# Attention: exponentials in two halves over three banks, maxima of 1024 columns over two pairs of banks

**Trace summary.** The page is one execution under the profiler, slowest core; times in us unless marked ns, Lnnn a source line. Parts: engine busy times, 40 slices in busy tenths (PEclk is TensorE's granted clock), DMA queues, the critical chain, the costliest instruction groups (busy, mean ns, idle before and its releaser), DMA issues. The chain is left out here.

```text
span 1483.5 us, 23729 instructions
## 1 busy us (share of the span) xinstructions
PE 1214.9 (82%) x7664; PEld 669.9 (45%) x7664; DVE 798.4 (54%) x1747; ACT 667.7 (45%) x935; POOL 298.5 (20%) x476
## 2 busy tenths in 40 slices
PE   4748999999995699947455799999999997399993
PEld 3332333333355588821223133333334567288882
DVE  2747888888854100046475788888884113500003
ACT  3513666666662233226043266666667322043430
POOL 4450011111000344320027001100110100234431
PEclk9976999999996799978678599999999997599997
DMA  6040111111001466410213011111100002256655
GB/s 101 18 143 22 32 30 31 29 32 32 22 2 43 139 194 184 156 48 4 60 43 141 30 33 34 33 32 31 29 27 1 33 0 85 91 153 200 200 182 162
DMA packets 66851, 106.24 MB, mean 72 GB/s; under 512 B 20124, under 2 KB 40228, under 8 KB 66532
## 3 DMA queue, kind: packets, MB, share of 16 engines
q1 hardware_dynamic: 59572, 90.94, 20.3%
q0 software_dynamic: 7040, 13.90, 3.5%
q10 hardware_dynamic: 176, 0.59, 0.1%
HBM read 82.43 MB, written 22.68 MB: 71 GB/s over the span
## 5 line engine op out<-in xcount | busy, mean ns | idle before, releaser
L668 DVE TENSOR_REDUCE arena<-PS 128x1 f32<-128x512 f32 x768 | 491.2, 684 | 108.0 <-PE PS L534 105.1
L614 ACT ACTIVATE arena<-PS 128x1024 f32<-128x1024 f32 x384 | 391.2, 1023 | 184.6 <-PE PS L544 183.4
L534 PE MATMUL PS<-arena 96*128 96x512 bf16 x768 | 305.2, 407 | 65.6 <-DMA arena<-qparts 26.3
L544 PE MATMUL PS<-arena 99*128 99x512 bf16 x768 | 232.3, 385 | 3.0 <-ACT arena L614 1.5
L556 PE MATMUL PS<-arena 128*32 128x256 f32 x3072 | 207.1, 387 | 0.1
L534 PEld LDWEIGHTS PS<-arena 96*128 96x128 bf16 x768 | 72.6, 98 | 295.7 <-DVE arena L668 203.9
L1075 DVE TENSOR_TENSOR arena<-PS,arena 128x384 f32<-128x384 f32 x34 | 19.0, 558 | 304.3 <-PE PS L1016 304.3
L1016 PE MATMUL PS<-arena 128*128 128x192 f32 x816 | 141.6, 330 | 1.6 <-DVE arena L1075 1.6
L1016 PEld LDWEIGHTS PS<-arena 128*128 128x128 f32 x816 | 131.7, 190 | 12.8 <-issue 12.8
L556 PEld LDWEIGHTS PS<-arena 128*32 128x32 f32 x3072 | 80.5, 109 | 116.3 <-ACT arena L614 56.8
L635 POOL TENSOR_TENSOR arena<-arena,ones 128x8 bf16<-128x8 f32 x48 | 9.7, 202 | 575.7 <-DVE arena L673 575.7
(11 more groups left out here) (169 smaller groups left out, 1137.6 us busy)
## 6 DMA issues: line engine op xcount, KB each, us to landing
arena<-in_moe_w SPq DMA_DIRECT2D x68, 576.0 KB, 4.0
kparts<-arena SPq DMA_DIRECT2D x24, 192.0 KB
qparts<-arena SPq DMA_DIRECT2D x24, 192.0 KB
arena<-kparts SPq DMA_DIRECT2D x48, 96.0 KB
arena<-qparts SPq DMA_DIRECT2D x48, 96.0 KB
arena<-yrows SPq DMA_DIRECT2D x12, 384.0 KB, 5.7
arena<-in_moe_b SPq DMA_DIRECT2D x34, 96.0 KB, 4.4
arena<-kparts SPq DMA_DIRECT2D x48, 64.0 KB
```

What stands on the lines that cost most here:

```text
L534: pe.matmul(PS[:, SQ_BANK[x % 2][half], :], KQ[1][s][0:KA, qb * P:(qb + 1) * P], KQ[0][s][0:KA, half * 512:(half + 1) * 512], start=True, ...
L544: last = pe.matmul(PS[:, 2 + 2 * (x % 2) + half, :], KQ[0][s][:, kb * P:(kb + 1) * P], KQ[1][s][:, half * 512:(half + 1) * 512], start=Tru ...
L614: act.activation(PR[:, x % 8, :].rearrange("p (a b) -> p a b", a=2), PS[:, 2 + 2 * (x % 2):4 + 2 * (x % 2), :], ACT.Exp).then_inc(sem("k_t ...
L668: v.tensor_reduce(MH[:, s, qb, half:half + 1], PS[:, SQ_BANK[x % 2][half], :], AX, ALU.max).then_inc(sem("max_part"), 1)
```

**Timings so far.**

- time, median of 3 runs: 1478.86 us (1477.9 to 1490.93)
- the profiled execution: time: 1485.61 us
- its span: 1483.5 us
- its mean granted TensorE clock: 0.903
- TensorE busy: 1214.9 us, 82%
- VectorE busy: 798.4 us, 54%
- ScalarE busy: 667.7 us, 45%
- GpSimd busy: 298.5 us, 20%
- exponentials (line 614): 384 operations, from 130.0 us to 1141.9 us
- maxima (line 668): 768 operations, from 107.7 us to 1127.7 us

**Computes.**

```python
z = jnp.einsum('bqhd,bkhd->bhqk', q * scale, k)
a = jax.nn.softmax(z, axis=-1)
o = jnp.einsum('bhqk,bkhd->bqhd', a, v)
return jnp.einsum('bqhd,hde->bqe', o, Wo) + bo
```

**Modification.** Maxima: one reduction reads 1024 columns in two neighbouring banks, and there are two such pairs, banks 0 and 1 and banks 5 and 6. The array of half maxima and the reduction that merged it are gone. Exponentials: one operation for each half of 512 columns, and the halves rotate over banks 2, 3 and 4. The number 64 is no multiple of three, so the last slot of each 64 is bank 3, and `sk_slot` finds how far back the same bank was last used. The order of TensorE changes: each half for the exponentials is issued by itself, both halves for the maxima stand ahead of `values`, and `values` waits for each half of the exponentials by itself. The other waits are renumbered.

```diff
@@ -171,7 +171,6 @@
         VC = at([P, NH, 8, HD], F32, 0)
         VS = at([P, 4, 8, VW], F32)
         KQ = [[at([KM, S], BF16) for _ in range(4)] for _ in range(2)]
-        MH = at([P, 4, 8, 2], F32)
         MX = at([P, 4, 8], F32)
         MR = at([P, 4, 8], F32)
         MS = at([P, 4, 32], BF16)
@@ -502,7 +501,12 @@
 
         NV = 8 * NH
         ALEAD, BLEAD = 16, 2
-        SQ_BANK, SQ_BACK = ((0, 1), (6, 1)), ((4, 2), (4, 2))
+        SQ_BANK = (0, 5)
+        SK_BANK = [2 + n % 3 for n in range(63)] + [3]
+
+        def sk_slot(x, half):
+            n = (2 * x + half) % 64
+            return SK_BANK[n], next(back for back in range(1, 64) if SK_BANK[(n - back) % 64] == SK_BANK[n])
 
         def steps(eng, body):
 
@@ -528,22 +532,23 @@
                 s, qb = x // 8 % 4, x % 8
                 if x % 8 == 0 and half == 0:
                     pe.wait_ge(sem(f"kq_{s}"), 96 * i + 96 * (x // 32 + 1))
-                n, back = 2 * x + half, SQ_BACK[x % 2][half]
+                if half == 0 and not (isinstance(i, int) and 32 * i + x < 2):
+                    pe.wait_ge(sem("max_part"), 32 * i + x - 1)
+                last = pe.matmul(PS[:, SQ_BANK[x % 2] + half, :], KQ[1][s][0:KA, qb * P:(qb + 1) * P],
+                                 KQ[0][s][0:KA, half * 512:(half + 1) * 512], start=True, stop=True)
+                if half == 1:
+                    last.then_inc(sem("sq_done"), 1)
+
+            def scores_k(i, x, half):
+                s, kb = x // 8 % 4, x % 8
+                if kb == 0 and half == 0:
+                    pe.wait_ge(sem(f"mrow_{s}"), 64 * i + 64 * (x // 32 + 1))
+                n = 2 * x + half
+                bank, back = sk_slot(x, half)
                 if not (isinstance(i, int) and 64 * i + n < back):
-                    pe.wait_ge(sem("max_part"), 64 * i + n - back + 1)
-                pe.matmul(PS[:, SQ_BANK[x % 2][half], :], KQ[1][s][0:KA, qb * P:(qb + 1) * P],
-                          KQ[0][s][0:KA, half * 512:(half + 1) * 512], start=True, stop=True).then_inc(sem("sq_done"), 1)
-
-            def scores_k(i, x):
-                s, kb = x // 8 % 4, x % 8
-                if kb == 0:
-                    pe.wait_ge(sem(f"mrow_{s}"), 64 * i + 64 * (x // 32 + 1))
-                if not (isinstance(i, int) and 32 * i + x < 2):
-                    pe.wait_ge(sem("k_taken"), 32 * i + x - 1)
-                for half in range(2):
-                    last = pe.matmul(PS[:, 2 + 2 * (x % 2) + half, :], KQ[0][s][:, kb * P:(kb + 1) * P],
-                                     KQ[1][s][:, half * 512:(half + 1) * 512], start=True, stop=True)
-                last.then_inc(sem("sk_done"), 1)
+                    pe.wait_ge(sem("k_taken"), 64 * i + n - back + 1)
+                pe.matmul(PS[:, bank, :], KQ[0][s][:, kb * P:(kb + 1) * P], KQ[1][s][:, half * 512:(half + 1) * 512],
+                          start=True, stop=True).then_inc(sem("sk_done"), 1)
 
             def values(i, x):
                 s, kb = x // 8, x % 8
@@ -551,8 +556,9 @@
                     pe.wait_ge(sem("vs_ready"), 4 * i + s + 1)
                     if not (isinstance(i, int) and 4 * i + s < 1):
                         pe.wait_ge(sem("o_evac"), 4 * i + s)
-                pe.wait_ge(sem("k_taken"), 32 * i + x + 1)
                 for j in range(4):
+                    if j % 2 == 0:
+                        pe.wait_ge(sem("k_taken"), 64 * i + 2 * x + 1 + j // 2)
                     last = pe.matmul(PS[VW * j:VW * (j + 1), 7, 0:S // 4], VS[:, s, kb, :], PR[:, x % 8, j * (S // 4):(j + 1) * (S // 4)],
                                      start=kb == 0, stop=kb == 7)
                 last.then_inc(sem("pv_done"), 1)
@@ -563,30 +569,32 @@
                 for half in range(2):
                     scores_q(0, a, half)
                 if a >= ALEAD - BLEAD:
-                    scores_k(0, a - (ALEAD - BLEAD))
+                    for half in range(2 if a < ALEAD - 1 else 1):
+                        scores_k(0, a - (ALEAD - BLEAD), half)
 
             def body(i, v0):
                 for x in range(0, 32, 2):
                     more_k = v0 is None or v0 + x + BLEAD < NV
                     more_q = v0 is None or v0 + x + ALEAD < NV
-                    if more_k:
-                        scores_k(i, x + BLEAD)
+                    scores_k(i, x + 1, 1)
                     if more_q:
                         scores_q(i, x + ALEAD, 0)
                         scores_q(i, x + ALEAD, 1)
                     if more_k:
-                        scores_k(i, x + BLEAD + 1)
+                        scores_k(i, x + BLEAD, 0)
+                        scores_k(i, x + BLEAD, 1)
                     if more_q:
                         scores_q(i, x + ALEAD + 1, 0)
+                        scores_q(i, x + ALEAD + 1, 1)
+                    if more_k:
+                        scores_k(i, x + BLEAD + 1, 0)
                     values(i, x)
                     values(i, x + 1)
-                    if more_q:
-                        scores_q(i, x + ALEAD + 1, 1)
 
             steps(pe, body)
 
-            pe.wait_ge(sem("max_part"), 2 * NV)
-            pe.wait_ge(sem("k_taken"), NV)
+            pe.wait_ge(sem("max_part"), NV)
+            pe.wait_ge(sem("k_taken"), 2 * NV)
             pe.wait_ge(sem("norm_done"), NH // 2)
             for j in range(4):
                 turn_cx(pe, j)
@@ -608,11 +616,11 @@
 
             def body(i, v0):
                 for x in range(32):
-                    act.wait_ge(sem("sk_done"), 32 * i + x + 1)
                     if not (isinstance(i, int) and 32 * i + x < 8):
                         act.wait_ge(sem("pv_done"), 32 * i + x - 7)
-                    act.activation(PR[:, x % 8, :].rearrange("p (a b) -> p a b", a=2),
-                                   PS[:, 2 + 2 * (x % 2):4 + 2 * (x % 2), :], ACT.Exp).then_inc(sem("k_taken"), 1)
+                    for half in range(2):
+                        act.wait_ge(sem("sk_done"), 64 * i + 2 * x + half + 1)
+                        act.activation(PR[:, x % 8, half * 512:(half + 1) * 512], PS[:, sk_slot(x, half)[0], :], ACT.Exp).then_inc(sem("k_taken"), 1)
                     if x % 8 == 1:
                         evac(i, x // 8 - 1)
 
@@ -628,7 +636,7 @@
             def split_max(i, h):
                 s = h % 4
                 c = Chain(pool, sem("max_split"), 12 * i + 3 * h)
-                pool.wait_ge(sem("max_whole"), 4 * i + h + 1)
+                pool.wait_ge(sem("max_part"), 32 * i + 8 * (h + 1))
                 if not (isinstance(i, int) and 4 * i + h < 4):
                     pool.wait_ge(sem("max_turned"), 4 * i + h - 3)
                 m = [MS[:, s, 8 * n:8 * n + 8] for n in range(3)]
@@ -663,14 +671,11 @@
         def attn_dve(v, l):
             def reduce_max(i, x):
                 s, qb = x // 8 % 4, x % 8
-                for half in range(2):
-                    v.wait_ge(sem("sq_done"), 64 * i + 2 * x + half + 1)
-                    v.tensor_reduce(MH[:, s, qb, half:half + 1], PS[:, SQ_BANK[x % 2][half], :], AX, ALU.max).then_inc(sem("max_part"), 1)
-                if qb == 7:
-                    v.wait_ge(sem("max_part"), 64 * i + 2 * x + 2)
-                    if not (isinstance(i, int) and 32 * i + x < 32):
-                        v.wait_ge(sem("max_parts"), 4 * i + x // 8 - 3)
-                    v.tensor_reduce(MX[:, s, :], MH[:, s, :, :], AX, ALU.max).then_inc(sem("max_whole"), 1)
+                if qb == 0 and not (isinstance(i, int) and 32 * i + x < 32):
+                    v.wait_ge(sem("max_parts"), 4 * i + x // 8 - 3)
+                v.wait_ge(sem("sq_done"), 32 * i + x + 1)
+                v.tensor_reduce(MX[:, s, qb:qb + 1], PS[:, SQ_BANK[x % 2]:SQ_BANK[x % 2] + 2, :].rearrange("p a b -> p (a b)"), AX, ALU.max)\
+                 .then_inc(sem("max_part"), 1)
 
             def turn_max(i, h):
                 v.wait_ge(sem("max_parts"), 4 * i + h + 1)
@@ -746,7 +751,7 @@
             with sp.Fori(0, NH // 4 - 1) as i:
                 for h in range(1, 5):
                     max_row(i, h)
-                    sp.wait_ge(sem("sk_done"), 32 * i + 8 * h)
+                    sp.wait_ge(sem("sk_done"), 64 * i + 16 * h)
                     load(i, h + 3)
             for h in range(1, 4):
                 max_row(NH // 4 - 1, h)
```

More of the change, by code:

```diff
@@ L52 @@
     "counted", "slot_onehot", "slots_placed", "tokens_ready", "rows_stored", "y_loaded0", "y_loaded1", "y_loaded2", "y_loaded3", "combined",
-    "tile_experts", "xt_evac", "tile_turned", "y_evac", "bo_added", "cxT_ready", "cx_turned", "k_taken", "max_whole", "exp_router", "kq_0", "kq_1", "kq_2", "kq_3", "ln_done", "ln_dve", "ln_root", "ln_scaled", "ln_turned",
+    "tile_experts", "xt_evac", "tile_turned", "y_evac", "bo_added", "cxT_ready", "cx_turned", "k_taken", "exp_router", "kq_0", "kq_1", "kq_2", "kq_3", "ln_done", "ln_dve", "ln_root", "ln_scaled", "ln_turned",
```

**Outcome.** The kernel now needs 3.8% less time.

The changed kernel took 1426.64 us (median of 4 runs, 1425.52 to 1428.36), the kernel before 1481.23 us beside it (4 runs). The ratio is 0.9622, with a 95% interval of 0.9574 to 0.967: faster by about 55 us. The profiled execution's span went from 1483.5 to 1426.5 us, at the same mean granted clock of 0.903.

The account below looks back on a forecast made before the run. TensorE, waiting for bank 1, was taken to bound steady attention; 42 us over 384 blocks and about 1.5 us for each layer's lead made 45 us, giving 1434 us, range 1412 to 1464 in 8 of 10 cases.

Parts of the forecast that it names:

- What bounds the kernel: Steady attention: TensorE is nearest its limit, 2.86 us own work in a 3.15 us pair, 0.29 us waiting for bank 1.
- The sum: A pair falls from 3.15 to 2.92 to 2.98 us; 42 us over 384 blocks plus the leads, 45 us in all.
- The lead: Each layer's lead of 16 blocks, where VectorE sets the pace: about 1.5 us shorter.
- The merged maxima: VectorE: two operations of 684 ns become one of about 1.21 us, gaining about 0.1 us a block; the small reduction goes.
- The exponentials: ScalarE: two halves take 1.19 us, about 2.5 us a pair, below TensorE's 2.86; with three banks TensorE should seldom wait.
- The strongest way to the other side: After the values VectorE starves while ScalarE holds back one of three banks: pair 3.25 us, 1498 us; slower overall 0.05.

**Why the prediction was right.**

**The main cause** is the fourth PSUM bank for the scores from which VectorE takes the maxima. Before, the second halves of all these scores shared one bank, bank 1, and TensorE stood about 0.3 us in every pair of blocks until VectorE had read it. (A pair of blocks is one round of TensorE's order; a head has four, a layer 96.) With the exponentials in halves over three banks, and the maxima in two operations in the order of before, the kernel took 1514.85 us with three banks for the maxima and 1419.38 us with four. Nothing else differs between the two. Against the kernel before (1483.75 us beside it) the second of them gains 64 us; the rest of the 95 us makes up for what the exponentials' new order had cost with three banks.

**What bounds the kernel.** The prediction said TensorE, held by bank 1. Right: most pairs of blocks took 3.15 us before, with a gap of about 0.3 us inside two neighbouring matmuls, and 2.84 us after with no gap; TensorE's own work in one was estimated at 2.86 us.

The Trainium skill, "Perfetto Trace Analysis", § Optimization Strategy, says that one gap that keeps coming back on the engine that should be full can mean too little SBUF or PSUM for the next tile. The trace agrees: the 0.3 us came back in pair after pair and went with one more bank.

**The sum.** The prediction let a pair fall from 3.15 us to between 2.92 and 2.98, which it took as 0.11 us a block or 42 us over 384 blocks, and added 3 us for the two leads: 1434 us. Measured were 48.5 us in the steady part, 0.126 us a block, and 5.8 us in the leads: 1426.64 us. The pair of after came out inside the range: three of the four pairs of a head take 2.84 us and the fourth about 3.21, behind VectorE's small operations for the head, which gives (3 x 2.84 + 3.21) / 4 = 2.93. What was mis-sized is the pair of before. The 3.15 us were read off one pair and stood for all, but there too the fourth pair is longer, 3.47 us, and the mean is (3 x 3.15 + 3.47) / 4 = 3.23. So a full pair gained 0.30 us. That the mean over the layer is only (302.4 - 277.8) / 96 = 0.26 us comes mostly from the last blocks of a layer, told of under the exponentials.

**The lead**, the time from a layer's first maximum to its first exponential. It was predicted to be 1.5 us shorter for each layer, since VectorE's operation gets shorter. It became 2.9 us shorter, and mostly for another reason: this term of the prediction had the wrong cause. With two operations over four banks the lead is already 19.7 us, against 21.9 with two over three, and 19.4 merged, so that the merged operation brought 0.3 us of it. In the lead too TensorE had been waiting for VectorE to free a bank, 0.36 us block after block in the kernel before:

```profile
113.20 1.03 PE L534 MATMUL PS<-arena 96*128 96x512 bf16 x2 [0.36 <-DVE arena L668]
```

The granted clock in the lead was 0.50 before and after, so it has no part in the difference.

**The merged maxima.** The prediction had VectorE gain about 0.1 us a block from one operation of 1024 columns. The size was about right, but it brought the kernel nothing and probably cost a little: with two operations over four banks the kernel took 1420.4 us, with the merged one 1426.64. One merged operation takes 1215 ns, and two in a row 2.35 us, 1.18 each. Of the operations of 512 columns, recorded with 680 ns, four in a row take 2.62 us with the second halves in the order of before, 1.31 us a block, and six in a row take 3.68 in the new order, 1.23 us a block, as neighbouring operations overlap. The saving is 0.05 to 0.13 us a block on an engine that isn't the limit. In return the merged operation hands back no bank before its end. In the changed kernel TensorE's pair stretches by 0.37 us once a head, behind VectorE's small operations; with two operations over four banks the same pair mostly takes 2.91 to 3.13 us, 0.07 to 0.29 more than the others. The two times come from different series, and the intervals of their ratios (0.9574 to 0.967, and 0.9558 to 0.9605) overlap, so the 6 us are likely and not certain. The traces agree with their sign: 277.8 us of attention in each layer merged, 273.7 in the first layer in two.

VectorE's timeline of the changed kernel, two merged maxima behind the small operations of a head:

```profile
324.83 0.43 DVE L699 STREAM_TRANSPOSE arena<-arena 128x256 f32<-128x256 f32 x1
...
325.85 2.35 DVE L677 TENSOR_REDUCE arena<-PS 128x1 f32<-128x1024 f32 x2
```

And that of the kernel with two operations over four banks, both halves ahead of the values:

```profile
321.70 3.68 DVE L676 TENSOR_REDUCE arena<-PS 128x1 f32<-128x512 f32 x6
```

TensorE's timeline of the changed kernel just behind those two merged maxima shows the stretched pair, 325.67 to 328.88: between the matmuls of 326.40 and those of 327.13 lie 0.73 us, where two of 512 columns need 0.44.

```profile
325.67 0.39 PE L550 MATMUL PS<-arena 99*128 99x512 bf16 x1
325.89 0.60 PE L537 MATMUL PS<-arena 96*128 96x512 bf16 x2
326.40 0.60 PE L550 MATMUL PS<-arena 99*128 99x512 bf16 x2
327.13 0.61 PE L537 MATMUL PS<-arena 96*128 96x512 bf16 x2
```

The Trainium skill, "Perfetto Trace Analysis", § Optimizing Scalar/DVE Operations, says that where ScalarE or VectorE isn't full but causes bubbles on other engines, breaking up instructions can let work be completed sooner. The runs agree: two maxima were as fast or faster than one, and far faster (1419.38 against 1487.38 us) where one half comes late.

**The exponentials.** Two halves were predicted to take 1.19 us a block instead of 1.02, 17% more of ScalarE's time, and to cost nothing. One half is recorded with about 600 ns, as estimated, but four in a row end after 2.23 us, 1.12 us a block or 9% more, since neighbouring ones overlap:

```profile
323.25 2.23 ACT L623 ACTIVATE arena<-PS 128x512 f32<-128x512 f32 x4 [0.61 <-PE PS L550]
```

That this costs nothing was right: in halves alone over their four banks the kernel took 1476.13 us, slightly less than before. What the halves bring is the bank that they free. The prediction also said that with three banks TensorE should seldom wait for ScalarE. Where scores for the maxima are issued too this holds: the pair of 2.84 us has no gap. In the last seven pairs of each layer, which have no scores for maxima, it doesn't hold. There TensorE in the changed kernel stops in every pair until ScalarE has read one of the three banks, and a pair takes 2.40 us, where the six from 416.87 to 429.87 us of the kernel before took 2.17:

```profile
388.45 0.39 PE L550 MATMUL PS<-arena 99*128 99x512 bf16 x1 [0.26 <-ACT arena L623]
```

That is about 3 us in the two layers, an estimate from these two pair lengths, which the change gives back.

**The strongest way to the other side** was that VectorE would starve, since maxima are handed over as pairs of banks and scores for the exponentials now stand first after the values; 1498 us. It did not happen, but the like is near: with a single matmul, the second half of every other block, moved back behind the values, VectorE stood idle for 0.78 to 0.90 us ahead of a merged maximum in three of four pairs, and the kernel took 1487.38 us. The order is therefore needed, and only because the maxima are merged: with two operations both orders take 1420 us within 1 us.

**What to carry to other kernels.**

When the engine that sets the pace stops for a fraction of a microsecond at the same matmul in every round, look up which buffer that matmul writes and who read it last: one more buffer there was worth 64 us here against the kernel before, and 95 us where the order of matmuls made the stop longer, while an operation saved on an engine with slack was worth nothing. Before such a stop is multiplied by the number of rounds, see whether all rounds are alike: here every fourth was longer, and the last seven of a layer had another limit. A buffer can be taken from an engine with slack by cutting its operation in two, even if that makes its total work longer. Merging two operations makes both of their buffers come free together and makes the first half wait for the second, so it has to be paid for with the order of the producer.

**What was not expected of the hardware.**

The order of matmuls and the count of banks do not add up. Moving one matmul ahead of the values cost 26 us with three banks, nothing with four and two operations, and gained 61 us with four and the merged operation. Freeing a bank of the exponentials without giving it to the maxima, in the exponentials' new order, cost about 31 us against the kernel before (1514.85 against 1483.65 us). No run tried that order and the exponentials' third bank apart, but the trace does part them in the full pairs: TensorE waits for bank 1, whose two users stand one matmul closer together, 0.51 us instead of 0.30, and a pair takes 3.37 us instead of 3.15.

Neighbouring maxima out of PSUM overlap: one of 512 columns is recorded with 680 ns, but six in a row end after 3.68 us, 0.61 us each. So do exponentials: one half of 512 columns is recorded with about 600 ns, four in a row end after 2.23 us, 0.56 us each.
